# Delta rule of a hybrid block: the same instructions of its slots in another hand-written order on four engines

## The chip, the core and the metric

The kernel runs on one core of one Trainium2 chip. That core has a matrix engine (TensorE; its matmuls are called PE in the profile, its weight loads PEld), a vector engine (DVE), an activation engine (ACT) and GpSimd (POOL). Each runs its own list of instructions strictly in order, and the lists meet only at semaphores. SyncE (SP) starts the DMAs. The metric is the time of one execution on the device in microseconds (us), as the median of repeated runs.

## The reference

Input is x of 4 batches, 512 tokens and 256 channels. Four blocks are added to it one after the other, each behind a layer norm: a gated delta rule (`attn_a`), a mixture of experts with 64 experts and top 8 (`ffn`), causal attention with 16 heads (`attn_b`) and the mixture again. Only the first block matters here. It has 16 key heads and 32 value heads of 128 channels. Its core, for every batch and value head, is

```
def step(state, inp):
    qt, kt, vt, gt, bt = inp
    state = state * jnp.exp(gt)[..., None, None]
    pred = jnp.einsum('bhk,bhkv->bhv', kt, state)
    delta = (vt - pred) * bt[..., None]
    state = state + kt[..., None] * delta[..., None, :]
    out = jnp.einsum('bhk,bhkv->bhv', qt, state)
    return (state, out)
```

Before it q, k, v come out of a projection, a causal convolution with 4 taps and SiLU, and q and k are normalized. After it the output is divided by its root mean square, gated with SiLU(z) and projected back to 256 channels.

## The kernel before, in words

`delta_rule` computes this in chunks of 128 tokens. A unit of work k is one key head and one chunk c of four (c runs fastest, so there are 64 units), for all 4 batches and both value heads that belong to the key head: 8 pairs of batch and value head, handled in two halves, .0 and .1. A unit passes three strands, each in another slot:

- **p** (slot k): the projections q, k, v0, v1, z0, z1 into PSUM banks 6 and 7 (L228), the convolution on DVE (L835: qc, kc_, v0c, v1c with taps .1 to .3, in place in the bank), the gates (L850: qg, kg, v0g, v1g), norms, and transposes (kt, kc, vt0, vt1). Each use of bank 6 or 7 on PE waits until the last reader of the use before it is through (`bank_free`): z0 waits for v1g, z1 for z0's reader, vt1 for kc's.
- **i** (slot k+1): decay factors (POOL D0 at L1010 builds gd, PE D at L553 multiplies, ACT D at L779 takes the exponential et, POOL EB at L1017 scales it), the products of k with k and with q (KK: PE L563, DVE L872 masks them), B (DVE L881), BH, BL and PT (POOL L1025, L1031, L1039), then the inverse of a triangular matrix by doubling: on PE E (L572), P0 to P5 (L585, L590, L594) and T0 to T5 (L610, L623, L628), each level needing DVE (V, a transpose at L894, and P at L900, L903, L905) and ACT (T at L784, L788, L791), then TR0 and TR1 (PE L635, L642), F (PE L650 to L654, DVE L910) and N (PE L662, DVE L916).
- **c** (slot k+2): the part that is sequential over the chunks of a head: the state's products with k (ks) and with q (qs), both at PE L676, then dl (L687), o (L695), s (L704), gt (L712) and out (L720) with their counterparts on DVE (ks L931, qs L939, dl L949, o L957, s L967, ga L974, out L980), ACT (osq L814, gt L819) and POOL (d2 L1046, ss L1057, oz L1069, ro L1077 and L1081). For c = 0 the state is zero: ks and qs have no matmuls there, and the slot is shorter.

What each engine does in a slot stands in the table `ORDER` (from L1086): a list of items "strand name.half" for each of the four engines, gone through once in every slot (`slots`). An item without a half does both. There are 66 slots, the first and last two with strands missing. Nothing but this table sets the order; the semaphore waits belong to the stages themselves and are the same wherever a stage stands. W0 and W1 split the weights of the next head (ACT L489, POOL L493), each in one slot of four.

Of the kernel before, what the change touches and what calls it, by code (L numbers as in the profile page):

```python
# [21 lines left out]
NUM_K, RATIO, D = 16, 2, 128  # L22
# [212 lines left out]
def attn_a(nc, core, w_in, wba_in, rows_in, taps_in, nw_in, wout_in):  # L235
    with ExitStack() as top:
        xh = top.enter_context(nc.sbuf_tensor("a_xh", [P, KT, BATCH * SEQ], F32R))
        xl = top.enter_context(nc.sbuf_tensor("a_xl", [P, KT, BATCH * SEQ], F32R))
        tab = top.enter_context(nc.sbuf_tensor("a_tab", [P, NUM_K, TABW], F32))
        bank = [top.enter_context(nc.psum_tensor(f"a_bank{i}", [P, 512], F32)) for i in range(8)]  # L240
        wr = top.enter_context(nc.sbuf_tensor("a_wr", [P, KT, WCOLS], F32))
        wh = top.enter_context(nc.sbuf_tensor("a_wh", [P, KT, WCOLS], F32R))
        wl = top.enter_context(nc.sbuf_tensor("a_wl", [P, KT, WCOLS], F32R))
        wor = top.enter_context(nc.sbuf_tensor("a_wor", [P, RATIO, HID], F32))
        wo = top.enter_context(nc.sbuf_tensor("a_wo", [P, 2, RATIO, HID], F32))
        nwt = top.enter_context(nc.sbuf_tensor("a_nw", [P, 1], F32))
        norm_transpose(nc, "na_", core, core.x, TILES, xh, xl, bank[0:2])
        factors(nc, core, xh, xl, tab, bank, wba_in, rows_in, taps_in)
        delta_rule(nc, core, top, xh, xl, tab, bank, wr, wh, wl, wor, wo, nwt, w_in, nw_in, wout_in)
# [110 lines left out]
def delta_rule(nc, core, ctx, xh, xl, tab, bank, wr, wh, wl, wor, wo, nwt, w_in, nw_in, wout_in):  # L360
# [10 lines left out]
    kt = sb("kt", [P, RING, BATCH, P])  # L371
# [11 lines left out]
    rk = sb("rk", [P, BATCH])  # L383
# [20 lines left out]
    qs = sb("qs", [P, UNITS, P])  # L404
    d1 = sb("d1", [P, UNITS, P])
    d2 = sb("d2", [P, UNITS, P])
# [3 lines left out]
    ro = sb("ro", [P, UNITS])  # L410
    gt = rn
# [572 lines left out]
    def pool_stage(pool, name, s, halves):  # L984
# [87 lines left out]
        elif name == "ro":  # L1072
# [11 lines left out]


    ORDER = {engine: [item.split() for item in order.replace("\n", " ").split("|")] for engine, order in dict(  # L1086
        tensor="""i D.0|c ks.0|i KK.0|c ks.1|p q|i KK.1|c qs.0|i D.1|p k|c dl.0|c qs.1|c o.0|i E|p v0|i P0|c dl.1|
            i T0|i P1|c o.1|i T1|c s.0|i P2|p v1|i T2|c s.1|i P3|c gt.0|i T3|c out.0|i P4|p sum|i T4|p z0|i P5|
            i TR0|p kt|i T5|c gt.1|p z1|i F.0|i TR1|i F.1|c out.1|p kc|p vt0|i N.0|p vt1|i N.1""",
        vector="""c ks.0|i KK.0|c ks.1|i B.0|i KK.1|p qc.1|c qs.0|p qc.2|p qc.3|i B.1|c dl.0|p qg|c qs.1|p kc_.1|i S|  # L1090
            p kc_.2|i V0|i P0|c o.0|c dl.1|p kc_.3|i V1|i P1|p v0c.1|c o.1|p kg|i V2|p v0c.2|i P2|c s.0|c ga.0|
            p v0c.3|i V3|i P3|p v1c.1|p v0g|p v1c.2|p v1c.3|i V4|i P4|p v1g|p sum|c out.0|c ga.1|i P5|c s.1|
            p z0|i F.0|p kt|i F.1|p z1|i N.0|c out.1|i N.1""",
        scalar="""i D.0|p q|p q0|i D.1|p W1|p k|p qt|p k0|p sqq|p v0|p v00|i T0|c osq.0|p kt_|i T1|c osq.1|p v1|i T2|
            p v10|p v0t|c gt.0|i T3|p W0|p v1t|i T4|p z0|i TR0|i T5|p sqk|c gt.1|i TR1|p z1|p kc|p vt0|p vt1""",
        gpsimd="""i D0.0|p q|p k|i EB.0|i D0.1|i BH.0|i EB.1|i BH.1|c d2.0|p v0|p v1|i PT.0|c d2.1|c ss.0|c oz.0|c ro|
            p W1|c ss.1|c oz.1|i BL.0|p W0|i BL.1|i PT.1|p rk|p sum""").items()}

    def slots(engine, stage, extra, order):
        for t in range(STEPS + 2):  # L1100
# [1063 lines left out]
```

## Time and profile before

| | before |
|---|---|
| median of 3 runs (lowest, highest) | 4185.49 us (4184.86, 4187.77) |
| the profiled execution itself | 4185.21 us |
| its span, first to last instruction | 4183.4 us |
| PE busy | 3860.4 us, 92% |
| DVE busy | 2969.0 us, 71% |
| POOL busy | 2224.9 us, 53% |
| ACT busy | 1910.8 us, 46% |
| mean granted TensorE clock | 0.977 |

The profile is one execution. Busy times of matmuls overlap, since they are pipelined: what counts on PE is the distance from the start of one group to the start of the next, and the idle time of the weight loads. "Waited for" names the engine whose semaphore came last. The delta rule takes from about 110 to 2552 us of the span; what follows is the other three blocks, which the change does not touch.

### The profile page before, as it was taken

What the parts mean: (1) busy time and instruction counts of PE and PEld (TensorE: products, weight loads), DVE (VectorE), ACT (ScalarE), POOL (GpSimd) and SP (SyncE); (2) the same over time, 40 slices, a digit from 0 to 9 for tenths busy, and PEclk for the clock granted to TensorE, in tenths of its full rate; (3) what the DMA queues carried; (4) which work ended last, traced back from release to release, by engine and by line L of the source; (5) the groups of instructions that cost most, each with busy time, mean ns of one, the idle gap of its engine ahead of it and who ended that gap; (6) DMA issues with size and microseconds to landing.
All of it is one profiled execution on the core that took longest, in us unless ns stands there. A gap on an engine that the chain in (4) does not pass through costs nothing. (4 is left out here: it accounts for less than half of the span.)

```text
span 4183.4 us, 114465 instructions
## 1 busy us (share of the span) xinstructions
PE 3860.4 (92%) x44534; PEld 3092.5 (74%) x44534; DVE 2969.0 (71%) x5291; ACT 1910.8 (46%) x4558; POOL 2224.9 (53%) x2594
## 2 busy tenths in 40 slices
PE   4899999999999999999999997999997999799998
PEld 3677777777777777777777775888885554688887
DVE  3688888888888888888888885666554443665565
ACT  1455555555555555555555553323222333333232
POOL 0566666666666666666666664444432221244442
PEclk9899999999999999999999998999998998899999
DMA  1000000000000000000000001322220000232321
GB/s 48 2 12 12 3 12 12 2 12 12 3 12 12 2 12 13 3 12 12 12 3 12 2 3 35 100 92 79 94 62 28 1 1 1 74 101 84 88 78 61
DMA packets 61299, 127.60 MB, mean 31 GB/s; under 512 B 12376, under 2 KB 17368, under 8 KB 58592
## 3 DMA queue, kind: packets, MB, share of 16 engines
q1 hardware_dynamic: 60768, 120.29, 9.2%
q8 instruction: 361, 5.91, 0.6%
q14 instruction: 170, 1.39, 0.1%
HBM read 117.09 MB, written 3.16 MB: 29 GB/s over the span
## 5 line engine op out<-in xcount | busy, mean ns | idle before, releaser
L1529 POOL TENSOR_TENSOR f_il<-f_a,f_ih 128x512 fp32r<-128x512 f32 x264 | 342.6, 1298 | 642.8 <-ACT f_ih L1450 642.8
L835 DVE SCALAR_TENSOR_TENSOR a_bank<-d_raw,d_tabk,a_bank 128x512 f32<-128x512 f32 x768 | 570.5, 743 | 39.1 <-ACT a_bank L738 20.4
L1488 ACT ACTIVATE f_th<-f_bank 128x512 f32<-128x512 f32 x264 | 157.8, 598 | 740.5 <-PE f_bank L228 740.5
L1571 DVE SCALAR_TENSOR_TENSOR f_a<-f_th,f_bank 128x512 f32<-128x512 f32 x264 | 181.6, 688 | 375.2 <-ACT f_th L1488 375.2
L228 PE MATMUL f_bank<-f_xh,f_guh 128*128 128x512 f32 x1024 | 407.6, 398 | 0.0
L228 PE MATMUL f_bank<-f_xl,f_guh 128*128 128x512 f32 x1024 | 404.9, 395 | 0.0
L228 PE MATMUL f_bank<-f_xh,f_gul 128*128 128x512 f32 x1024 | 404.4, 395 | 0.0
L730 ACT ACTIVATE d_raw<-a_bank 128x512 f32<-128x512 f32 x256 | 153.4, 599 | 416.4 <-PE a_bank L228 416.4
L1410 PE MATMUL f_bank<-f_dph,f_il 128*128 128x256 f32 x1024 | 289.5, 283 | 0.0
L1410 PE MATMUL f_bank<-f_dph,f_ih 128*128 128x256 f32 x1024 | 287.8, 281 | 1.7 <-POOL f_il L1529 1.7
L1410 PE MATMUL f_bank<-f_dpl,f_ih 128*128 128x256 f32 x1024 | 289.3, 282 | 0.0
L1017 POOL TENSOR_TENSOR d_gm<-d_et,d_tabk 128x512 f32<-128x512 f32 x128 | 133.1, 1040 | 268.0 <-ACT d_et L779 268.0
L720 PE MATMUL a_bank<-a_wo,d_rn 128*128 128x256 f32 x1024 | 255.8, 393 | 21.2 <-ACT d_rn L819 21.2
L1010 POOL TENSOR_TENSOR d_gd<-cf,d_tabk 128x512 fp32r<-128x512 f32 x256 | 271.5, 1081 | 3.9
L228 PE MATMUL a_bank<-a_xh,a_wh 128*128 128x512 f32 x512 | 229.6, 448 | 15.3 <-POOL a_wl L493 8.9
L1584 DVE TENSOR_TENSOR f_a<-f_a,f_wb 128x512 f32<-128x512 f32 x256 | 218.8, 855 | 23.8 <-POOL f_il L1529 0.9
L228 PEld LDWEIGHTS f_bank<-f_xh,f_gul 128*128 128x128 f32 x1024 | 192.3, 188 | 48.0
L720 PEld LDWEIGHTS a_bank<-a_wo,d_rn 128*128 128x128 f32 x1024 | 186.4, 192 | 49.1 <-ACT d_rn L819 28.6
L228 PEld LDWEIGHTS f_bank<-f_xh,f_guh 128*128 128x128 f32 x1024 | 193.6, 189 | 35.9
L228 PEld LDWEIGHTS f_bank<-f_xl,f_guh 128*128 128x128 f32 x1024 | 193.5, 189 | 35.8
L1025 POOL TENSOR_TENSOR d_bh<-d_gm,cf 128x512 f16<-128x512 f32 x128 | 163.0, 1273 | 101.5 <-DVE d_gm L881 101.5
L746 ACT ACTIVATE d_th<-a_bank 128x512 f32<-128x512 f32 x256 | 151.5, 592 | 121.5 <-DVE a_bank L835 119.4
(306 smaller groups left out, 11497.7 us busy)
## 6 DMA issues: line engine op xcount, KB each, us to landing
f_wb<-f_held SPq DMA_DIRECT2D x512, 128.0 KB, 3.0
f_gur<-in_gu SPq DMA_DIRECT2D x16, 1024.0 KB, 6.2
a_wr<-in_w SPq DMA_DIRECT2D x16, 768.0 KB, 4.3
f_dpr<-in_dp SPq DMA_DIRECT2D x16, 512.0 KB, 7.6
a_wor<-in_wout SPq DMA_DIRECT2D x16, 256.0 KB, 4.6
x<-in_x SPq DMA_DIRECT2D x1, 2048.0 KB, 8.3
f_wb<-f_held SPq DMA_DIRECT2D x8, 256.0 KB, 3.6
out_x<-x SPq DMA_DIRECT2D x1, 2048.0 KB, 7.5
```

Source lines behind the costliest of these rows:

```text
L228: m = nc.tensor.matmul(out, a, b, start=first and n == 0, stop=last and n == 3 * len(parts) - 1)
L720: m = nc.tensor.matmul(cbank[h][:, j * HID:(j + 1) * HID], gt[:, 2 * (HB * h + j) + v, :], wo[:, s.par, v, :], start=v == 0, stop=v == RAT ...
L730: nc.scalar.activation(raw[:, blk, :, TAPS - 1:], b3(pb(name)), ACT.Copy).then_inc(M["raw_ready"].handle, 1)
L746: nc.scalar.activation(th[:, blk % 2, :, :], b3(pb(list(USE)[blk])), ACT.Tanh, scale=0.5).then_inc(M["tanh_ready"].handle, 1)
L835: m = nc.vector.scalar_tensor_tensor(y, raw[:, blk, :, j - 1:j - 1 + P], tap(s.par, blk, j - 1), y, ALU.mult, ALU.add)
L1010: m = nc.gpsimd.tensor_tensor(gd[:, j, :, :], tile_of(core.incl, HU), wide(fact(s.par, s.c, which, HU * h, HU * h + HU), HU), ALU.mult)
L1025: nc.gpsimd.tensor_tensor(bh[:, hs(h), :], bn[:, hs(h), :], tile_of(core.ident, HU), ALU.add).then_inc(M["bh_ready"].handle, 1)
L1410: m = nc.tensor.matmul(bank[6 + j // 2][:, j % 2 * HID:(j % 2 + 1) * HID], a[:, g, cols], b, start=u.first and j % 2 == 0 and n == 0, stop ...
L1488: nc.scalar.activation(th[:, u.n % 2, :], bank[u.n % 2][:, :], ACT.Tanh, scale=0.5).then_inc(M["th"].handle, 1)
L1529: nc.gpsimd.tensor_tensor(il[:, u.n % IRING, :], a3[:, u.n % 2, :], ih[:, u.n % IRING, :].bitcast(F32), ALU.subtract).then_inc(M["il"].han ...
L1571: nc.vector.scalar_tensor_tensor(a1[:, two, :], th[:, two, :], 1.0, bank[two][:, :], ALU.add, ALU.mult).then_inc(M["a1"].handle, 1)
L1584: m = nc.vector.tensor_tensor(a3[:, two, :], a2[:, two, :], wb[:, n % RINGW, :], ALU.mult)
```

## The change

Only the table `ORDER` changes. Every engine runs the same stages, once per slot, in another order.

```
         tensor="""i D.0|c ks.0|i KK.0|c ks.1|p q|i KK.1|c qs.0|i D.1|...
-            i T0|i P1|c o.1|i T1|c s.0|i P2|p v1|i T2|c s.1|i P3|c gt.0|i T3|...
+        tensor="""c ks.0|i D.0|c ks.1|i KK.0|p q|c qs.0|i KK.1|i D.1|...
+            i T0|c s.0|i P1|c o.1|i T1|i P2|p v1|i T2|c gt.0|i P3|c s.1|i T3|...
```

(The first line is the beginning of the old table for TensorE; the two lines with + replace what they show.) The rest of the change, by engine:

- PE: s.0 goes ahead of P1 and o.1; gt.0 goes ahead of P3 and s.1 behind it; TR0 goes ahead of P5; F.0 and F.1 stand together, then out.1, then TR1.
- DVE: ks.0 and ks.1 together at the slot's start, then KK.0, B.0, qs.0, two taps of q, KK.1; kc_.2 and kc_.3 one place earlier, kg ahead of V1; s.0 ahead of V2; v0c.2 with v0c.3 and v1c.1 with v1c.2 side by side; ga.1 and s.1 ahead of P5, kt ahead of F.0; out.0 and out.1 together near the end, ahead of N.
- ACT: kt_ ahead of T0, W1 behind T0, sqq behind v0t, W0 behind gt.1.
- POOL: q's halo ahead of D0.0; d2.0, ss.0 and BL.0 ahead of d2.1; PT.0 behind ro; oz.1 ahead of ss.1; W0 at the slot's end.

Three places in the built programs. PE, from the transposes and N at a slot's end into the next slot (bank 2 and 3 receive N and KK, bank 0 and 1 D, bank 4 and 5 the state products):

```order
L662 MATMUL a_bank3<-d_ut,d_pm 128x128 x4
L553 MATMUL a_bank0<-d_gd,d_later 128x512
L554 MATMUL a_bank0<-d_gd,d_later 128x512
L676 MATMUL a_bank4<-d_st,d_kq 128x256 x2
L563 MATMUL a_bank2<-d_kq 128x256 x2
L676 MATMUL a_bank5<-d_st,d_kq 128x256 x2
```

```order
L662 MATMUL a_bank3<-d_ut,d_pm 128x128 x4
L676 MATMUL a_bank4<-d_st,d_kq 128x256 x2
L553 MATMUL a_bank0<-d_gd,d_later 128x512
L554 MATMUL a_bank0<-d_gd,d_later 128x512
L676 MATMUL a_bank5<-d_st,d_kq 128x256 x2
L563 MATMUL a_bank2<-d_kq 128x256 x2
```

The first fence is before, the second after: ks.0 (bank 4) has moved ahead of D.0, and ks.1 ahead of KK.0. DVE at the same place, before and then after:

```order
L931 SCALAR_TENSOR_TENSOR d_rn<-a_bank4,d_tabk,d_vt 128x128 x4
L872 TENSOR_TENSOR d_kqm<-a_bank2,cf 128x512
L931 SCALAR_TENSOR_TENSOR d_rn<-a_bank5,d_tabk,d_vt 128x128 x4
L881 TENSOR_TENSOR d_gm<-d_gm,d_kqm 128x512
L872 TENSOR_TENSOR d_kqm<-a_bank3,cf 128x512
L835 SCALAR_TENSOR_TENSOR a_bank6<-d_raw,d_tabk,a_bank6 128x512
L939 TENSOR_TENSOR d_qs<-a_bank4,d_tabk 128x512
```

```order
L931 SCALAR_TENSOR_TENSOR d_rn<-a_bank4,d_tabk,d_vt 128x128 x4
L931 SCALAR_TENSOR_TENSOR d_rn<-a_bank5,d_tabk,d_vt 128x128 x4
L872 TENSOR_TENSOR d_kqm<-a_bank2,cf 128x512
L881 TENSOR_TENSOR d_gm<-d_gm,d_kqm 128x512
L939 TENSOR_TENSOR d_qs<-a_bank4,d_tabk 128x512
L835 SCALAR_TENSOR_TENSOR a_bank6<-d_raw,d_tabk,a_bank6 128x512 x2
L872 TENSOR_TENSOR d_kqm<-a_bank3,cf 128x512
```

KK.0 (bank 2) now stands behind both halves of ks, and qs.0 (L939) ahead of the taps. PE in the middle of a slot, from T0 to out.0, without the projection v1 (L228), before and after:

```order
L610 MATMUL a_bank1<-d_pp,d_up 32x32 x32
L585 MATMUL a_bank0<-d_tp,d_bh 32x32 x32
L695 MATMUL a_bank5<-d_d1,d_pt 128x128 x4
L610 MATMUL a_bank1<-d_pp,d_up 32x32 x32
L704 MATMUL a_bank4<-d_d2,d_kt 128x256 x2
L585 MATMUL a_bank0<-d_tp,d_bh 32x32 x32
...
L610 MATMUL a_bank1<-d_pp,d_up 32x32 x32
L704 MATMUL a_bank5<-d_d2,d_kt 128x256 x2
L585 MATMUL a_bank0<-d_tp,d_bh 32x32 x32
L712 MATMUL a_bank4<-cf,d_oo 128x128 x4
L610 MATMUL a_bank1<-d_pp,d_up 32x32 x32
L720 MATMUL a_bank4<-a_wo,d_rn 128x256 x4
```

```order
L610 MATMUL a_bank1<-d_pp,d_up 32x32 x32
L704 MATMUL a_bank4<-d_d2,d_kt 128x256 x2
L585 MATMUL a_bank0<-d_tp,d_bh 32x32 x32
L695 MATMUL a_bank5<-d_d1,d_pt 128x128 x4
L610 MATMUL a_bank1<-d_pp,d_up 32x32 x32
L585 MATMUL a_bank0<-d_tp,d_bh 32x32 x32
...
L610 MATMUL a_bank1<-d_pp,d_up 32x32 x32
L712 MATMUL a_bank4<-cf,d_oo 128x128 x4
L585 MATMUL a_bank0<-d_tp,d_bh 32x32 x32
L704 MATMUL a_bank5<-d_d2,d_kt 128x256 x2
L610 MATMUL a_bank1<-d_pp,d_up 32x32 x32
L720 MATMUL a_bank4<-a_wo,d_rn 128x256 x4
```

Behind T0 (L610) there now stands s.0 (L704), and nothing stands any more between T1 and P2; behind T2 the short gt.0 (L712) stands where the longer s.1 did.

## Rows read from the trace of the kernel before

**Rows 1.** Stages: window, us, busy (x instructions) PE, PEld, DVE, ACT, POOL, clock, DMA.
```profile
110.00:2552.00 2442.00, 2285.46 (x35238) 1857.63 (x35238) 2016.13 (x3719) 1376.15 (x3599) 1609.08 (x1983) 1.00 0.03 8
1488.30:1526.50 38.20, 36.51 (x558) 29.80 (x556) 31.53 (x61) 21.20 (x56) 24.49 (x31) 1.00 0.01 2
1526.50:1563.60 37.10, 33.47 (x546) 26.97 (x542) 30.78 (x55) 21.13 (x57) 23.78 (x30) 1.00 0.01 3
```
**Rows 2.** Waits of the weight loads, 1488.3 to 1526.5: us in total, times, longest.
```profile
PEld a_bank L585 <- ACT d_tp L784: 1.0, 2, 0.7
PEld a_bank L695 <- DVE d_d L949: 0.7, 1, 0.7
PEld a_bank L628 <- DVE d_pm L905: 0.5, 1, 0.5
PEld a_bank L720 <- ACT d_rn L819: 0.4, 1, 0.4
PEld a_bank L546 <- issue: 0.3, 1, 0.3
```
**Rows 3.** Timeline of PE, the slot's start: start us, us, instruction.
```profile
1488.26 0.48 PE L553 MATMUL a_bank<-d_gd,d_later 128*128 128x512 f32 x1
1492.78 1.02 PE L563 MATMUL a_bank<-d_kq 128*128 128x256 f32 x4
1493.64 1.03 PE L676 MATMUL a_bank<-d_st,d_kq 128*128 128x256 f32 x4
1494.31 0.58 PE L553 MATMUL a_bank<-d_gd,d_later 128*128 128x512 f32 x1
```
**Rows 4.** Timeline of DVE, the same slot from its start to v1g.
```profile
1489.93 1.13 DVE L931 SCALAR_TENSOR_TENSOR d_rn<-a_bank,d_tabk,d_vt 128x128 f32<-128x128 f32 x4 [0.53 <-issue]
1492.69 0.69 DVE L881 TENSOR_TENSOR d_gm<-d_gm,d_kqm 128x512 f32<-128x512 f32 x1
1493.84 0.69 DVE L872 TENSOR_TENSOR d_kqm<-a_bank,cf 128x512 f32<-128x512 f32 x1 [0.46 <-PE a_bank L563]
1497.25 0.68 DVE L881 TENSOR_TENSOR d_gm<-d_gm,d_kqm 128x512 f32<-128x512 f32 x1
1502.04 0.42 DVE L900 TENSOR_TENSOR d_pp<-a_bank,ch 128x256 f16<-128x256 f32 x1 [0.31 <-PE a_bank L585]
1511.98 1.64 DVE L835 SCALAR_TENSOR_TENSOR a_bank<-d_raw,d_tabk,a_bank 128x512 f32<-128x512 f32 x2
1514.28 0.69 DVE L850 SCALAR_TENSOR_TENSOR d_v<-d_th,a_bank 128x512 f32<-128x512 f32 x1
```
**Rows 5.** Timeline of POOL: D0.1 in three slots (full, c = 0, and the next).
```profile
1490.68 2.04 POOL L1010 TENSOR_TENSOR d_gd<-cf,d_tabk 128x512 fp32r<-128x512 f32 x2
1528.96 2.67 POOL L1010 TENSOR_TENSOR d_gd<-cf,d_tabk 128x512 fp32r<-128x512 f32 x2
1566.37 2.04 POOL L1010 TENSOR_TENSOR d_gd<-cf,d_tabk 128x512 fp32r<-128x512 f32 x2
```
**Rows 6.** Timeline of DVE: B.0 in the last two of those slots.
```profile
1529.21 1.52 DVE L881 TENSOR_TENSOR d_gm<-d_gm,d_kqm 128x512 f32<-128x512 f32 x1
1568.03 0.93 DVE L881 TENSOR_TENSOR d_gm<-d_gm,d_kqm 128x512 f32<-128x512 f32 x1
```
**Rows 7.** Timeline of PE, the slot's middle and late part.
```profile
1502.95 0.37 PE L610 MATMUL a_bank<-d_pp,d_up 32*32 32x32 f16 x32
1503.86 0.37 PE L585 MATMUL a_bank<-d_tp,d_bh 32*32 32x32 f16 x32 [0.54 <-ACT d_tp L784]
1505.55 1.13 PE L704 MATMUL a_bank<-d_d,d_kt 128*128 128x256 f32 x4
1506.61 0.37 PE L585 MATMUL a_bank<-d_tp,d_bh 32*32 32x32 f16 x32
1511.55 1.99 PE L720 MATMUL a_bank<-a_wo,d_rn 128*128 128x256 f32 x8 [0.31 <-ACT d_rn L819]
1515.16 0.38 PE L228 MATMUL a_bank<-a_wh,a_xh 128*128 128x256 f32 x1
```

More of the change, by code:

```diff
@@ L1086, in delta_rule @@
     ORDER = {engine: [item.split() for item in order.replace("\n", " ").split("|")] for engine, order in dict(
[L1087 to L1097, printed above, removed]
+        tensor="""c ks.0|i D.0|c ks.1|i KK.0|p q|c qs.0|i KK.1|i D.1|p k|c dl.0|c qs.1|c o.0|i E|p v0|i P0|c dl.1|
+            i T0|c s.0|i P1|c o.1|i T1|i P2|p v1|i T2|c gt.0|i P3|c s.1|i T3|c out.0|i P4|p sum|i T4|p z0|i TR0|
+            i P5|p kt|i T5|c gt.1|p z1|i F|c out.1|i TR1|p kc|p vt0|i N.0|p vt1|i N.1""",
@@ new lines, in delta_rule @@
+        vector="""c ks|i KK.0|i B.0|c qs.0|p qc.1|p qc.2|i KK.1|p qc.3|i B.1|c dl.0|p qg|p kc_.1|c qs.1|p kc_.2|i S|
+            p kc_.3|i V0|i P0|c o.0|c dl.1|p kg|i V1|i P1|p v0c.1|c o.1|c s.0|i V2|i P2|c ga.0|p v0c.2|p v0c.3|
+            i V3|i P3|p v1c.1|p v1c.2|p v0g|p v1c.3|i V4|i P4|p v1g|c ga.1|p sum|c s.1|i P5|p z0|p kt|i F.0|
+            p z1|i F.1|c out|i N""",
+        scalar="""i D.0|p q|p q0|i D.1|p k|p qt|p k0|p v0|p v00|p kt_|i T0|p W1|c osq.0|i T1|c osq.1|p v1|i T2|p v10|
+            c gt.0|p v0t|p sqq|i T3|p v1t|i T4|p z0|i TR0|i T5|p sqk|c gt.1|p W0|p z1|i TR1|p kc|p vt0|p vt1""",
@@ L1099, in slots @@
+        gpsimd="""p q|i D0.0|p k|i EB.0|i D0.1|i BH.0|i EB.1|i BH.1|p v0|p v1|c d2.0|c ss.0|i BL.0|c d2.1|c oz.0|c ro|
+            i PT.0|p W1|c oz.1|c ss.1|i BL.1|i PT.1|p rk|p sum|p W0""").items()}
     def slots(engine, stage, extra, order):
```

## The prediction

> **What bounds the kernel now.** I read the stages first. Only the delta rule is touched: 2442 us of the span, at full TensorE clock, so no clock effect is in the sum. A full slot takes 38.3 us and one with c = 0 takes 37.1 [rows 1]; 16 x (3 x 38.3 + 37.1) = 2432 us is nearly all of it. Every slot of a kind looks like the next, so what the change does to one full slot, times 48, and to one short slot, times 16, is the answer. 0.2% (8.4 us, about what a measurement of this kernel can tell from no change) is 0.13 us in each of 64 slots.
>
> In a full slot PE's matmuls cover 36.5 of 38.2 us, but DVE is busy for 31.5 too [rows 1]. The waits of the weight loads come next: 1.0 us for ACT's copy of T (tp), 0.7 for DVE's dl, 0.5 for P5's copy, 0.4 for gt's copy, 0.3 at vt1 [rows 2]. Their sum is 2.9 us, the most that any order could take out of PE's list: 64 x 2.9 = 186 us, the far bound below.
>
> The timelines then show that PE does not set the slot alone. DVE takes up KK.1 at 1493.84, when PE's group that began at 1492.78 is through, and from there to v1g at 1514.28 it runs almost without a gap; the only marked one is 0.31 us before P0 [rows 4]. PE's z0 begins at 1515.16 [rows 7], and z0 needs the bank that v1g reads until 1514.28 + 0.69 = 1514.97. So the slot is: PE to 1493.8, then 20 us of DVE, then z0 and PE's tail. An order that only fills PE's gaps in the middle is caught again at z0.
>
> **The change, part by part** (times on the clock of the slot that begins at 1488.26).
>
> Nothing is added or removed: no instruction, DMA or byte. All terms are waits.
>
> *Slot's start, PE.* ks.0 moves ahead of D.0 and takes its place at about 1488.3 [rows 3]; at 1.03 us for the group and 0.1 for the semaphore DVE can begin ks.0 at 1489.4, not 1489.93 [rows 4]. ks.1 now has D.0 ahead of it: PE at about 1489.6, DVE at 1490.7; then KK.0 at 1491.8 and B.0 at 1492.4 (now 1492.69 [rows 4]). The half microsecond gained is not kept. DVE's next item is qs.0, and PE does it behind q, in the very place that KK.1 has now: 1492.78 to 1493.80 [rows 3]. DVE waits for it until 1493.84. From there to B.1 stand the same five instructions as now in another order (now 3.41 us, 1493.84 to 1497.25 [rows 4]). Term: 0.
>
> *Slot's start, POOL.* D.0 comes about 0.75 us later, so et.0, EB.0 and D0.1 shift by 0.8: D0.1 from 1490.68 [rows 5] to about 1491.5 to 1493.5, right over B.0 at 1492.4. B.0 reads only SBUF. Two rows price that: with c = 0, B.0 begins 0.25 us after D0.1 and takes 1.52 us while POOL's pair stretches from 2.04 to 2.67; in the slot behind it B.0 takes 0.93 and POOL nothing extra [rows 5, 6]. By the first, B.0 ends at 1493.9, POOL at 1494.1. The first costs DVE 0.05 to 0.1 us after 1493.84, and D.1 on PE (1494.31 [rows 3]) has its operand with 0.15 us in hand. If B.0 must wait for all of the pair it ends at 1494.1 to 1494.2: 0.3. If the two miss each other: 0. Bounds 0 to +0.3; I take +0.05, since B.0 comes between POOL's two instructions, as in the 1.52 row.
>
> The Trainium skill, page "SBUF — State Buffer", section "SBUF: two separate sides", says that VectorE with two SBUF inputs and GpSimd share a port as an exclusive lock, held for a whole instruction. The trace agrees with that form: 0.93 is 0.69 plus a short wait for the end of the POOL instruction. By the page B.0 loses all of POOL's second instruction whenever that one is first, which is the rival priced at 0.3 below.
>
> *Slot's middle.* T0 starts at 1502.95 and P1 at 1503.86, of which 0.54 is idle [rows 7]. s.0 goes in there. It needs DVE's o.0, which comes about 0.2 later since one more tap stands ahead: s.0 at 1503.35, and at 1.06 us (1505.55 to 1506.61 [rows 7]) P1 at 1504.4, T1 at 1505.8. But P2 now follows T1 directly and waits for ACT's T1, as P1 waited for T0 (0.91 us start to start): 1506.7, against 1506.61 now. The hole has moved, not gone: +0.1. Behind T2 stands gt.0 (0.66) in place of s.1: P3 comes 0.2 sooner, s.1 then makes T3 0.2 later, but out.0 no longer waits for ACT's gt (0.31 idle [rows 7]): it starts at 1511.35, not 1511.55. PE then leads by 0.2 until z0.
>
> *DVE to v1g.* DVE stands still now 0.31 by the mark (0.39 from start to start) before P0 [rows 4] and 0.07 before dl.1; both waits go, since more DVE work lies ahead of them. New ones: 0.07 for P1, 0.14 for o.1. Two taps of one block side by side cost 0.22 more, because the second waits for the first (1.64 for a pair, 0.75 for one [rows 4]: 0.88 + 0.75); v0c.2 and .3 become such a pair, the v1c pair is only moved: +0.23. Sum -0.46 + 0.21 + 0.23 = -0.02, so v1g stands at 1514.3 as before, z0 at 1515.15, and PE's lead of 0.2 is gone. This is the step on which the forecast rests.
>
> *Slot's end.* TR0 ahead of P5 delays P5's copy by 0.2 to 0.3. T5 behind it waits now for that copy and for ACT's ut from TR0, which end within 0.2 us of each other (0.5 of load wait [rows 2]); ut comes sooner, the copy later: 0. gt.1 no longer waits for s.1: -0.05. F.1 and out.1 ahead of TR1 is the same work; N.0 needs TR1's copy at about 1525.0 and PE reaches it at 1525.2. vt1 still waits for kc's copy (0.3 [rows 2]). kt ahead of F.0 makes F.0 on DVE 0.8 later, but N.0 needs it only 2 us on. Term: -0.05 to +0.1, taken +0.02.
>
> *Once in four slots.* W0 on POOL ends just ahead of D0.0, which then finishes some 0.5 us before D.0, now behind ks.0, wants it. If it were late by as much, 15 x 0.5 = 7.5 us at most. W1 on ACT and POOL falls into slack. Taken 0. *Short slots:* ks and qs give PE nothing to move; 0, bounds -0.1 to +0.1.
>
> **Sum.** Start +0.05, middle and DVE's stretch together -0.02, end between -0.05 and +0.1, taken +0.02: 48 x 0.05 = +2.4 us on the profiled execution's 4185.2 (span 4183.4 and 1.8 around it; the median of the runs is 0.3 above). Forecast 4188 us.
>
> **The rivals.**
>
> *A, the lock bites (slower).* B.0 waits for POOL's whole second instruction in every full slot, and everything behind it on DVE to v1g shifts: 48 x 0.25 to 0.3 = 12 to 14 us, 4199. It decides from the point where B.0's delay passes 1493.84 by more than 0.15. For it: B.0 lands in the middle of the pair; against: in the c = 0 slots B.0 got in between. Chance 0.20.
>
> *B, D.1 late (slower).* gd comes after PE has reached D.1 and the loss goes on through et.1, EB.1 and B.1 to dl and o.0, where PE already waits 0.7 [rows 2]. Price 0.4 a full slot: 48 x 0.4 = 19 us, 4205. It would need POOL 0.5 later than worked out. Chance 0.11.
>
> *C, z0 does not hold PE (faster).* If DVE reaches v1g 0.2 sooner than I have it (the pair of taps hidden, o.1's wait absent), PE keeps the lead behind out.0 and adds gt.1's 0.05: 64 x 0.2 = 13 us, 4172. For it: 1.0 + 0.4 us of waits on ACT [rows 2] do get work put into them. Against: DVE has no gap left there. Chance 0.25.
>
> *D, nothing tells (the forecast).* The holes move and DVE's stretch keeps its length. Chance 0.44.
>
> **How the numbers follow.** Faster by over 0.2%: C, 0.25. Slower by over 0.2%: A and B and a little of D's upper end, 0.33. Within: 0.42. The range takes in C at 4172 with a margin for 0.25 a slot, and A and B up to 4208: 4169 to 4208.
>
> **What would show it.** In the changed profile: full slots of 38.3 to 38.4 us; DVE idle before ks.0 about 0.3 and before qs.0 up to 0.8; the weight loads waiting for tp before P2, no longer before P1, and not before out.0; z0 beginning within 0.1 us of the end of v1g; B.0 (L881) at 0.9 to 1.5 us in half its instances, and D0.1 pairs of 2.6 us in full slots. If z0 begins well after v1g has ended, C's step is the right one; if gd appears among PE's waits in full slots, B's is; if v1g comes 0.25 later with B.0 at 1.5 or more, A's is. Wrong altogether would be full slots outside 38.0 to 38.8.

## The result, and the profile after

| | before | after |
|---|---|---|
| median of the compared runs (lowest, highest) | 4185.17 us (4180.01, 4187.77), 4 runs | 4139.72 us (4136.42, 4147.04), 4 runs |
| ratio after / before, 95% interval | | 0.9895 [0.9878, 0.9912] |
| profiled execution, its span | 4185.21, 4183.4 us | 4147.04, 4145.1 us |
| PE, DVE busy | 3860, 2969 us | 3845, 2968 us |
| mean granted TensorE clock | 0.977 | 0.975 |

The change makes the kernel 45 us (1.1%) faster; forecast was 4188 us, no change, with a range down to 4169. The work is the same, so 38 us less span at 15 us less matmul time is waits taken out of the path.

The stages of the profile after, with the columns of [rows 1]: the whole delta rule, a full slot, a slot with c = 0.

```profile
110.00:2522.00 2412.00, 2275.53 (x35270) 1857.19 (x35271) 2015.94 (x3724) 1357.89 (x3607) 1655.72 (x1986) 0.99 0.03 8
1467.80:1505.50 37.70, 36.33 (x560) 29.76 (x558) 31.81 (x61) 20.89 (x56) 25.82 (x31) 1.00 0.01 2
1655.20:1691.40 36.20, 33.08 (x544) 26.79 (x542) 30.48 (x55) 20.86 (x56) 23.64 (x30) 1.00 0.01 2
```

A full slot went from 38.30 to 37.71 us, a short one from 37.05 to 36.21 (medians, from the end of one N to the end of the next on PE). Summed over 46 full and 16 short slots that is 26.4 + 13.1 = 39.5 us. The last slot with a strand i but no projections grew by 4.0, the stretch ahead of the first N by 1.9, and the part behind the last N, which the change does not touch, was 4.7 shorter. That part lay between 1628 and 1640 us in the profiled executions of all kernels here, so the last term is scatter; small terms are read from slots, not from total times.

Below, "offset" is the time since the slot's start: 1488.23 us before, 1467.82 after, in the slot of [rows 3, 4, 7]. First the middle of that slot on PE in the profile after (start us, us, instruction, idle time before it), which answers to [rows 7]:

```profile
1482.55 0.37 PE L610 MATMUL a_bank<-d_pp,d_up 32*32 32x32 f16 x32
1482.95 1.13 PE L704 MATMUL a_bank<-d_d,d_kt 128*128 128x256 f32 x4
...
1485.39 0.37 PE L610 MATMUL a_bank<-d_pp,d_up 32*32 32x32 f16 x32
1486.31 0.37 PE L585 MATMUL a_bank<-d_tp,d_bh 32*32 32x32 f16 x32 [0.54 <-ACT d_tp L784]
...
1490.88 1.99 PE L720 MATMUL a_bank<-a_wo,d_rn 128*128 128x256 f32 x8
...
1494.22 0.35 PE L623 MATMUL a_bank<-d_pp,d_up 32*32 32x32 f16 x15
1494.56 0.36 PE L228 MATMUL a_bank<-a_wh,a_xh 128*128 128x256 f32 x1
```

s.0 (L704) fills the hole behind T0; the 0.54 us wait for ACT's copy now stands before P2, as forecast. Up to there PE is where it was (T0 at offset 14.7 in both). out.0 has lost its wait and starts at offset 23.06 instead of 23.32, as forecast. But z0 starts at 26.74 instead of 26.93: of PE's lead of 0.26 us, 0.19 is left where the forecast had none.

DVE in the same slot, against [rows 4]:

```profile
1472.08 0.69 DVE L881 TENSOR_TENSOR d_gm<-d_gm,d_kqm 128x512 f32<-128x512 f32 x1
1473.44 0.69 DVE L939 TENSOR_TENSOR d_qs<-a_bank,d_tabk 128x512 f32<-128x512 f32 x1 [0.67 <-PE a_bank L676]
...
1485.50 0.69 DVE L957 TENSOR_TENSOR d_oo<-a_bank,d_qs 128x512 f32<-128x512 f32 x1
...
1493.73 0.69 DVE L850 SCALAR_TENSOR_TENSOR d_v<-d_th,a_bank 128x512 f32<-128x512 f32 x1
```

qs.0 waits 0.67 us in the place where KK.1 waited 0.46: the front gives nothing, as forecast. v1g stands at offset 25.91, not 26.05.

Then the slot's end, before. These rows were not among those of the prediction: T4's last group, T5, gt.1 and z1 on PE, the copy of P5, s.1 and the reader of z0 on DVE.

```profile
1514.88 0.35 PE L623 MATMUL a_bank<-d_pp,d_up 32*32 32x32 f16 x15
...
1518.24 0.41 PE L628 MATMUL a_bank<-d_pm,d_ut 64*64 64x64 f16 x8 [0.29 <-ACT d_ut L796]
1518.72 0.66 PE L712 MATMUL a_bank<-cf,d_oo 128*128 128x128 f32 x4
1519.41 0.35 PE L228 MATMUL a_bank<-a_wh,a_xh 128*128 128x256 f32 x1
...
1517.25 0.69 DVE L905 CAST d_pm<-a_bank 64x512 f16<-64x512 f32 x1 [1.01 <-PE a_bank L594]
1517.97 0.69 DVE L967 TENSOR_TENSOR d_st<-a_bank,d_st 128x512 f32<-128x512 f32 x1
1518.58 0.68 DVE L860 SCALAR_TENSOR_TENSOR d_zg<-d_th,a_bank 128x512 f32<-128x512 f32 x1
```

And after:

```profile
1497.63 0.41 PE L628 MATMUL a_bank<-d_pm,d_ut 64*64 64x64 f16 x8 [0.29 <-DVE d_pm L905]
1497.97 0.66 PE L712 MATMUL a_bank<-cf,d_oo 128*128 128x128 f32 x4
1498.38 0.36 PE L228 MATMUL a_bank<-a_wh,a_xh 128*128 128x256 f32 x1
...
1495.16 0.67 DVE L967 TENSOR_TENSOR d_st<-a_bank,d_st 128x512 f32<-128x512 f32 x1
1496.79 0.69 DVE L905 CAST d_pm<-a_bank 64x512 f16<-64x512 f32 x1 [0.96 <-PE a_bank L594]
1497.52 0.69 DVE L860 SCALAR_TENSOR_TENSOR d_zg<-d_th,a_bank 128x512 f32<-128x512 f32 x1
```

Before, DVE idles 1.01 us for P5, and only then does s.1 and z0's reader. That reader ends at 1519.26, and z1 starts at 1519.41, 0.15 behind it: z1 waits for the bank. gt.1 too waits for s.1 (end 1518.66, gt.1 0.06 behind). After, s.1 is done in the idle time ahead of P5. T5 to gt.1 shrinks from 0.48 to 0.34 us, gt.1 to z1 from 0.69 to 0.41: together 0.42 us a slot, and nothing behind z1 takes it back. In the list of waits of before, the weight loads over the whole delta rule, both stand, z1's under "issue", without the name of its releaser (us in total, times, longest):

```profile
PEld a_bank L228 <- issue: 18.4, 67, 1.9
PEld a_bank L712 <- DVE d_st L967: 8.4, 46, 0.2
```

and after only this is left of them:

```profile
PEld a_bank L228 <- issue: 3.0, 7, 1.0
```

62 of the 67 waits, one in each slot, are z1's: 0.24 us each, 14.7 us in all. "issue" means that the profile shows nothing it waited for; here it was the bank: in every full slot z1 starts 0.15 us behind the end of z0's reader. The list of waits for the one slot of [rows 2] had both lines as well:

```profile
PEld a_bank L228 <- issue: 0.2, 1, 0.2
PEld a_bank L712 <- DVE d_st L967: 0.2, 1, 0.2
```

### The profile page after: what moved, and what is told of

It is laid out like the page before. It is cut to its first block and busy times, and to the rows that moved or that the text cites. A ratio compares the mean times of both kernels' runs of the same rounds, so it can differ in the third digit from the quotient of the medians.

```text
span 4145.1 us, 114416 instructions
## 1 busy us (share of the span) xinstructions
PE 3845.0 (93%) x44534; PEld 3087.7 (74%) x44534; DVE 2967.6 (72%) x5291; ACT 1891.4 (46%) x4558; POOL 2269.7 (55%) x2594
## 3 DMA queue, kind: packets, MB, share of 16 engines
q14 instruction: 169, 1.38, 0.1%
## 5 line engine op out<-in xcount | busy, mean ns | idle before, releaser
L228 PE MATMUL f_bank<-f_xh,f_guh 128*128 128x512 f32 x1024 | 406.4, 397 | 0.0
L228 PE MATMUL f_bank<-f_xl,f_guh 128*128 128x512 f32 x1024 | 404.0, 395 | 0.0
L228 PE MATMUL f_bank<-f_xh,f_gul 128*128 128x512 f32 x1024 | 403.5, 394 | 0.0
L1010 POOL TENSOR_TENSOR d_gd<-cf,d_tabk 128x512 fp32r<-128x512 f32 x256 | 292.2, 1163 | 0.1
L228 PE MATMUL a_bank<-a_xh,a_wh 128*128 128x512 f32 x512 | 230.2, 450 | 15.1 <-POOL a_wl L493 8.9
L228 PEld LDWEIGHTS f_bank<-f_xh,f_gul 128*128 128x128 f32 x1024 | 191.8, 187 | 47.8
L228 PEld LDWEIGHTS f_bank<-f_xh,f_guh 128*128 128x128 f32 x1024 | 192.8, 188 | 35.7
L228 PEld LDWEIGHTS f_bank<-f_xl,f_guh 128*128 128x128 f32 x1024 | 192.8, 188 | 35.6
L2007 DVE TENSOR_REDUCE b_nm<-b_sbank 128x2 f32<-128x1024 f32 (+3 forms) x128 | 105.8, 826 | 143.7 <-PE b_sbank L1769 143.4
L1410 PEld LDWEIGHTS f_bank<-f_dph,f_ih 128*128 128x128 f32 x1024 | 194.5, 190 | 13.8 <-POOL f_il L1529 2.1
```

What stands on the lines that cost most here:

```text
L228: m = nc.tensor.matmul(out, a, b, start=first and n == 0, stop=last and n == 3 * len(parts) - 1)
L1010: m = nc.gpsimd.tensor_tensor(gd[:, j, :, :], tile_of(core.incl, HU), wide(fact(s.par, s.c, which, HU * h, HU * h + HU), HU), ALU.mult)
L1410: m = nc.tensor.matmul(bank[6 + j // 2][:, j % 2 * HID:(j % 2 + 1) * HID], a[:, g, cols], b, start=u.first and j % 2 == 0 and n == 0, stop ...
```

## The experiments

Only `ORDER` differs from kernel to kernel. Slots in us are from each run's trace (medians), ratios are to the kernel before on the same chip. 0.001 of ratio is 4.2 us.

| kernel | ratio [95%] | full slot | c = 0 slot |
|---|---|---|---|
| before | 1 | 38.30 | 37.05 |
| after | 0.9895 [0.9878, 0.9912] | 37.71 | 36.21 |
| b_tail | 0.9951 [0.9938, 0.9963] | 37.89 | 36.64 |
| a_tail_back | 0.9987 [0.9978, 0.9996] | 38.27 | 36.77 |
| b_mid | 1.0265 [1.0250, 1.0280] | 40.28, many 39.6 | 38.40 |
| b_mid_kt | 1.0078 [1.0064, 1.0092] | 39.08 | 36.92 |
| b_mid2 | 0.9954 [0.9941, 0.9966] | 38.08 | 36.74 |
| b_mid_s0 | 1.0001 [0.9992, 1.0010] | 38.33 | 37.09 |
| b_mid_gt | 1.0003 [0.9993, 1.0012] | 38.33 | 37.01 |
| b_mid2_tail | 0.9899 [0.9884, 0.9914] | 37.67 | 36.34 |
| a_front | 0.9913 [0.9900, 0.9927] | 37.71, one in three 38.27 | 36.37 |
| a_front_w0 | 0.9893 [0.9880, 0.9907] | 37.69 | 36.37 |
| a_tr1 | 0.9895 [0.9881, 0.9908] | 37.66 | 36.16 |
| a_best | 0.9889 [0.9875, 0.9902] | 37.67 | 36.15 |

**b_tail: the kernel before, one pair swapped.**

```diff
 DVE of before
-... c ga.1|i P5|c s.1|p z0|...
+... c ga.1|c s.1|i P5|p z0|...
```

> The kernel before with one pair swapped in VectorE's list: s.1 stands ahead of P5's copy, not behind it. Theory 1 (the slot's end): s.1 now falls into VectorE's idle time ahead of P5, so gt.1's bank is free 0.06 us before TensorE comes and z0's gate is read 0.6 us earlier, which frees z1's bank; z1 starts 0.37 us earlier in every slot and nothing behind it catches up: 64 x 0.37 = 24 us, 4161 us. Theory 2 (the middle of the slot is the whole gain, the end follows it): no change, 4185 us. Theory 3 (the slot's start, and the port): no change.

Theory 1 holds. The slot's end in this run, PE and DVE:

```profile
1504.41 0.66 PE L712 MATMUL a_bank<-cf,d_oo 128*128 128x128 f32 x4
1504.82 0.36 PE L228 MATMUL a_bank<-a_wh,a_xh 128*128 128x256 f32 x1
...
1501.98 0.68 DVE L967 TENSOR_TENSOR d_st<-a_bank,d_st 128x512 f32<-128x512 f32 x1
1503.81 0.69 DVE L860 SCALAR_TENSOR_TENSOR d_zg<-d_th,a_bank 128x512 f32<-128x512 f32 x1
```

z1 follows gt.1 by 0.41, as in the profile after, and z0's reader ended at 1504.50, 0.32 ahead: no wait. One swap of two items gives 0.41 us in most slots and 20 us of the 45 by the ratio. The first full slot after each with c = 0 gains only 0.27, and the trace shows why. There ga.1, beside POOL's BL and PT, takes twice the 0.68 us of the third full slot:

```profile
1575.91 1.39 DVE L974 TENSOR_TENSOR d_oo<-d_qs,d_ro 128x512 f32<-128x512 f32 x1
```

So s.1 and P5's copy come late and z0's reader ends at 1579.35. z1 starts at 1579.50, 0.15 behind it: in this slot it still waits for the bank. In the kernel before, ga.1 took 1.38 us there too, but that fell into the idle time ahead of P5.

**a_tail_back: the changed kernel with that pair set back.**

```diff
 DVE of after
-... c ga.1|p sum|c s.1|i P5|p z0|...
+... c ga.1|p sum|i P5|c s.1|p z0|...
```

> The changed kernel with that pair set back: s.1 behind P5's copy on VectorE. Theory 1: z1 waits again, 0.37 to 0.41 us a slot, 64 of them: 4164 to 4166 us. Theory 2: no change, 4140 us. If both kernels' middle matters only because the end no longer waits, the loss is larger, up to the whole 45 us.

The loss was larger than either number: 0.56 us in every slot, 38.27 against 38.30 before. With the changed kernel's other orders in place, all that it gains in a full slot hangs on this pair. To T5 the two traces agree within 0.02 us; then, on PE and DVE:

```profile
1516.66 0.66 PE L712 MATMUL a_bank<-cf,d_oo 128*128 128x128 f32 x4 [0.23 <-DVE d_st L967]
1517.34 0.36 PE L228 MATMUL a_bank<-a_wh,a_xh 128*128 128x256 f32 x1
...
1516.52 0.68 DVE L860 SCALAR_TENSOR_TENSOR d_zg<-d_th,a_bank 128x512 f32<-128x512 f32 x1
```

gt.1 waits 0.23 for s.1, z1 0.14 behind the end (1517.20) of z0's reader. The loss is 0.15 more than b_tail's gain, and the traces show where: PE does TR0 ahead of P5 in the changed kernel, so P5's copy comes 0.14 later than in b_mid2 below (offset 28.97 against 28.83), and with s.1 queued behind that copy, s.1 and z1 come 0.14 later too. With s.1 ahead the order of TR0 and P5 costs nothing (a_best below). No run sets back this pair and that order together.

**b_mid: the kernel before with the changed middle on PE and DVE alone.** On DVE the tap kc_.2 stays behind S here; the changed kernel has it ahead.

```diff
 PE of before
-i T0|i P1|c o.1|i T1|c s.0|i P2|p v1|i T2|c s.1|i P3|c gt.0|i T3
+i T0|c s.0|i P1|c o.1|i T1|i P2|p v1|i T2|c gt.0|i P3|c s.1|i T3
 DVE of before, from S to v1c.3
+kc_.2|kc_.3|V0|P0|o.0|dl.1|kg|V1|P1|v0c.1|o.1|s.0|V2|P2|ga.0|v0c.2|v0c.3|V3|P3|v1c.1|v1c.2|v0g|v1c.3
```

> The kernel before with the middle alone of the changed one, on TensorE (s.0 behind T0, gt.0 and s.1 swapped) and VectorE (kc_.3, kg, s.0 and the taps as in the changed kernel). Theory 2 (the lead that out.0 gains survives z0): 0.19 us in a full slot and 0.4 in a short one, 48 x 0.19 + 16 x 0.4 = 15.5 us, 4170 us. The forecast's step (VectorE's stretch to v1g takes the lead back): 4185 us, z0 within 0.05 us of where it was.

Both expectations missed: 111 us slower. DVE and ACT in the slot's middle:

```profile
1568.45 0.58 ACT L746 ACTIVATE d_th<-a_bank 128x512 f32<-128x512 f32 x1
...
1569.07 0.69 DVE L850 SCALAR_TENSOR_TENSOR d_k<-d_th,a_bank 128x512 f32<-128x512 f32 x1 [1.40 <-ACT d_th L746]
```

DVE's kg, moved forward, waits 1.40 us for ACT's tanh kt_, which still stands behind T0 and osq.0.

**b_mid_kt: b_mid, and kt_ ahead of T0 on ACT.**

```diff
 ACT of b_mid
-p v00|i T0|c osq.0|p kt_|i T1
+p v00|p kt_|i T0|c osq.0|i T1
```

> The kernel before with the changed middle on TensorE and VectorE, as in the run b_mid, and one item more: ScalarE's kt_ ahead of T0 instead of behind osq.0. Theory: b_mid lost 1.7 us a slot only because VectorE reached kg 1.3 us before ScalarE had its tanh (kt_ ended at 17.25 us of the slot), and v1 and the taps behind it slid; with kt_ ahead that wait is gone and the time comes back to 4170 to 4185 us. Rival: the swap of gt.0 and s.1 on TensorE without ScalarE's gt.0 ahead of v0t costs too: it stays above 4230 us.

The wait before kg is gone and the time fell by 78 us by the ratios, but not to the level of before. Both expectations missed again. The rival named PE and ACT for the rest; the trace puts it at POOL:

```profile
1529.01 1.02 POOL L1081 TENSOR_TENSOR d_ro<-d_mo,half_power 128x4 f32<-128x4 f32 x1
...
1530.06 0.69 DVE L974 TENSOR_TENSOR d_oo<-d_qs,d_ro 128x512 f32<-128x512 f32 x1 [0.65 <-POOL d_ro L1081]
```

ga.0 waits for ro in 47 slots, 31.3 us in all, where the run lost 33. POOL ends ro's first half at offset 20.51 here and at 19.27 in b_mid2, where ss.0 no longer stands between d2.1 and oz.0. No run changes POOL alone: b_mid2 moves items of ACT as well.

**b_mid2: the changed middle on all four engines, start and end as before.**

```diff
 as b_mid, kc_.1 ahead of qs.1 and kc_.2 ahead of S on DVE, and
 ACT   +k0|v0|v00|kt_|T0|W1|osq.0|T1|osq.1|v1|T2|v10|gt.0|v0t|sqq|T3
 POOL  +v0|v1|d2.0|ss.0|BL.0|d2.1|oz.0|ro|PT.0|W1|oz.1|ss.1|W0|BL.1|PT.1
```

> The kernel before with the changed middle on all four engines, its slot's start and its slot's end as before. If the lead at out.0 (0.26 us in a full slot) survives z0 and the end follows it: 48 x 0.19 + 16 x 0.3 = 14 us, 4168 us. The forecast's step (VectorE's stretch to v1g takes it back): 4182 to 4185 us.

The lead survives: z0 at offset 26.76, 0.22 us a full slot and 0.31 a short one, 15 us by the slots and 19 by the ratio. The forecast's step is wrong. (On DVE the changed middle is more than kc_.2 and kc_.3 one place earlier: kc_.1 stands ahead of qs.1, kc_.2 ahead of S and kc_.3 ahead of V0.)

**b_mid_s0 and b_mid_gt: b_mid2 with one half of the middle set back.**

```diff
 b_mid_s0, PE   -T0|s.0|P1|o.1|T1|P2    +T0|P1|o.1|T1|s.0|P2
 b_mid_s0, DVE  -o.1|s.0|V2|P2|ga.0     +o.1|V2|P2|s.0|ga.0
 b_mid_gt, PE   -T2|gt.0|P3|s.1|T3      +T2|s.1|P3|gt.0|T3
 b_mid_gt, ACT  -gt.0|v0t               +v0t|gt.0
```

> The run b_mid2 (the changed middle on all four engines, ratio 0.9954) with s.0 back: behind T1 on TensorE, behind P2's copy on VectorE. The prediction's step (filling the hole behind T0 only moves it to P2): the same as b_mid2, or 0.1 us a slot less, 4160 to 4168 us on 4185. Rival (the filled hole is what gives the lead): 0.2 us a slot more, 64 x 0.2 = 13 us above b_mid2, ratio 0.9985.

> The run b_mid2 with the other half back: s.1 ahead of P3 and gt.0 behind it on TensorE, v0t ahead of gt.0 on ScalarE. The prediction's step (out.0 no longer waits for ScalarE's copy of gt, 0.26 us): that wait is back and b_mid2's gain with it, ratio 0.9985 to 1.000. Rival (s.0's move carries it): the same as b_mid2, 0.9954.

Either half alone is worth nothing; in both runs the whole 0.25 us is gone. They lose it on different engines. b_mid_s0, DVE and then PE:

```profile
1508.05 0.42 DVE L900 TENSOR_TENSOR d_pp<-a_bank,ch 128x256 f16<-128x256 f32 x1 [0.35 <-PE a_bank L585]
...
1515.36 0.69 DVE L850 SCALAR_TENSOR_TENSOR d_v<-d_th,a_bank 128x512 f32<-128x512 f32 x1
...
1515.57 0.35 PE L623 MATMUL a_bank<-d_pp,d_up 32*32 32x32 f16 x15
1516.19 0.36 PE L228 MATMUL a_bank<-a_wh,a_xh 128*128 128x256 f32 x1 [0.27 <-DVE d_v L850]
```

PE has its lead at out.0 (offset 23.05) and loses it at z0, exactly as the forecast said: v1g ends at 1516.05 and z0 starts 0.14 later. DVE is late because it waits 0.35 for P2 where s.0 stood. In b_mid_gt the wait for gt's copy is back and PE itself is late:

```profile
1512.87 1.99 PE L720 MATMUL a_bank<-a_wo,d_rn 128*128 128x256 f32 x8 [0.31 <-ACT d_rn L819]
```

There z0 follows T4's last group by 0.28 us, with v1g's end (offset 26.78) 0.19 ahead of it; v1g came later too, since DVE waited for the later P3. So z0 has two conditions, PE's T4 and DVE's v1g, and the trace tells which one holds it: 0.28 behind T4, or 0.14 behind v1g's end. Before, z0 (1515.16) stood 0.28 behind T4 (1514.88) and 0.19 behind v1g's end: PE held it, by 0.05 us. In the changed kernel z0 (1494.56) stands 0.14 behind the end of v1g and 0.34 behind T4: DVE holds it, by 0.06. The change moved both, and had to.

**b_mid2_tail: both gains on the kernel before.** b_mid2 with the pair of b_tail swapped.

> The same with VectorE's s.1 ahead of P5's copy. If the two gains add (0.37 to 0.41 us a slot on top of b_mid2): 24 to 26 us below b_mid2, about 4143 us. If the swap is worth more once the middle is early, as the run a_tail_back says (0.56 us): 36 us below b_mid2. If the changed kernel's other moves (slot's start, TR0 ahead of P5, F and out.1) bring nothing, this run stands within 5 us of the changed kernel's 4140 us.

They add: 0.41 us below b_mid2, 25 us, and in a full slot (37.67) at the changed kernel's level. Middle and one swap are all of the gain there; the new start, TR0 ahead of P5 and the new order of F, out.1 and TR1 give nothing more. A short slot (36.34) stays 0.13 us longer than in the changed kernel.

**a_front and a_front_w0: the changed kernel with the old start, then W0's old place too.**

```diff
 PE of after    -ks.0|D.0|ks.1|KK.0|q|qs.0|KK.1|D.1   +D.0|ks.0|KK.0|ks.1|q|KK.1|qs.0|D.1
 DVE of after   -ks|KK.0|B.0|qs.0|qc.1|qc.2|KK.1|qc.3|B.1
                +ks.0|KK.0|ks.1|B.0|KK.1|qc.1|qs.0|qc.2|qc.3|B.1
 POOL of after  -q|D0.0                               +D0.0|q
 a_front_w0, POOL  -oz.1|ss.1|BL.1|PT.1|rk|sum|W0     +oz.1|ss.1|W0|BL.1|PT.1|rk|sum
 a_front_w0, ACT   -gt.1|W0|z1                        +T3|W0|v1t
```

> The changed kernel with the slot's start of the kernel before on TensorE, VectorE and GpSimd (D.0, ks, KK, qs; D0.0 ahead of q). The forecast's step (the start is worth 0 to +0.05 us a full slot): 4137 to 4140 us, with 1 to 2 us less in the last delta-rule slot, where D.0 no longer stands behind ks.0. Rival: the start is what brings D.1 forward by 0.16 us in the short slots: 16 x 0.16 = 2.6 us more there, 4141 us. If the start were part of the gain in the full slots, over 4145 us.

> The run a_front with one thing more set back: W0 (the split of the next head's weights, on GpSimd and ScalarE, once in four slots) stands where the kernel before has it, not behind sum. In a_front one full slot in four took 38.27 us instead of 37.70. Theory: there GpSimd's W0 holds D0.0 up, and D.0, first on TensorE, waits; in the changed kernel ks.0 ahead of D.0 covers it. Then this run has all full slots at 37.7 and stands 16 x 0.56 = 9 us below a_front (ratio to before 0.989). Rival: the long slots come from something else of the start: same time as a_front (0.991).

Two of three full slots are as in the changed kernel: the start is worth 0 there. The third is 0.56 us longer. POOL and PE of a_front at the start of that slot:

```profile
1429.16 2.37 POOL L493 TENSOR_TENSOR a_wl<-a_wr,a_wh 128x1024 fp32r<-128x1024 f32 x1
1431.48 2.04 POOL L1010 TENSOR_TENSOR d_gd<-cf,d_tabk 128x512 fp32r<-128x512 f32 x2
...
1433.57 0.50 PE L553 MATMUL a_bank<-d_gd,d_later 128*128 128x512 f32 x1 [0.34 <-POOL d_gd L1010]
```

W0 holds D0.0 up, and PE's D.0 waits for it, first in line. In a_front_w0 D0.0 starts at 1426.54, 3.9 us before D.0, and the full slots are all at 37.69. The changed start gains nothing itself, but pays for W0's new place.

The short slots stay 0.16 us longer without the changed start. D0.1 on POOL and D.1 on PE there, in a_front:

```profile
1661.46 2.67 POOL L1010 TENSOR_TENSOR d_gd<-cf,d_tabk 128x512 fp32r<-128x512 f32 x2
1664.18 0.50 PE L553 MATMUL a_bank<-d_gd,d_later 128*128 128x512 f32 x1 [1.32 <-POOL d_gd L1010]
```

and in the changed kernel:

```profile
1657.69 2.48 POOL L1010 TENSOR_TENSOR d_gd<-cf,d_tabk 128x512 fp32r<-128x512 f32 x2
1660.23 0.50 PE L553 MATMUL a_bank<-d_gd,d_later 128*128 128x512 f32 x1 [1.16 <-POOL d_gd L1010]
```

B.0 falls otherwise against POOL's pair, which is stretched 0.19 us less, and D.1 waits for it in either case. B.0 starts 0.14 us behind the pair's start here and takes 1.44 us; in a_front it is 0.25 and 1.52.

**a_tr1 and a_best: F, TR1 and out.1 in the old order; then P5 ahead of TR0 too.**

```diff
 PE of after, a_tr1  -F|out.1|TR1    +F.0|TR1|F.1|out.1
 a_best, besides     -z0|TR0|P5|kt   +z0|P5|TR0|kt
```

> The changed kernel with TensorE's F.0, TR1, F.1, out.1 in the order of the kernel before (TR1 ahead of out.1). Theory: in a slot with projections TR1's copy is needed only by N.0, 0.9 us behind out.1, so nothing changes there; in the last delta-rule slot, which has no projections, TR1's copy comes 2 to 4 us sooner: 4136 to 4138 us. Rival: out.1 ahead of TR1 lets VectorE add it earlier, ahead of N.0, and is worth 0.1 us a slot: 4146 us.

> The changed kernel with TR1 ahead of out.1 (as in a_tr1) and P5 ahead of TR0 on TensorE, as the kernel before has both. Theory: in a slot with projections both orders cost the same; only the last delta-rule slot gets shorter, by 3 us: ratio 0.989, 4137 to 4139 us. Rival: P5 ahead of TR0 brings P5's copy 0.1 us forward and T5 with it, 64 x 0.1 = 6 us more, 4132 us.

The last delta-rule slot, of before, of after and of a_tr1 (columns as in [rows 1]):

```profile
2514.00:2546.20 32.20, 26.50 (x488) 20.80 (x486) 20.05 (x40) 10.38 (x31) 21.16 (x22) 0.95 0.01 3
```

```profile
2476.40:2512.60 36.20, 28.04 (x488) 21.81 (x486) 20.35 (x40) 10.49 (x31) 21.26 (x22) 0.91 0.01 2
```

```profile
2471.60:2505.00 33.40, 26.16 (x488) 20.67 (x485) 19.99 (x40) 10.47 (x31) 21.71 (x22) 0.95 0.01 2
```

The last slot is 2.8 us shorter, as expected, but this is not shown to be TR1's doing alone, since the granted clock differs too (0.91 and 0.95). b_mid2, b_mid_s0 and b_mid_gt all have the slot's end of the kernel before, and their last slots took 32.5, 35.4 and 36.5 us at a clock of 0.95, 0.86 and 0.81. At a like clock (0.90 and 0.91) the slot took 33.4 to 34.6 in b_tail, b_mid and b_mid_kt, with TR1 ahead of out.1, and 35.3 to 36.3 in a_front_w0, a_tail_back and the changed kernel, with TR1 behind: by these the order is worth 1 to 3 us, an estimate. The 0.05 us in the other slots was not expected, nor resolved. In the times neither run can be told from the changed kernel. The rival of a_best fails: T5 still waits 0.29 us, for ACT's copy of TR0 (L796) instead of P5's. Both copies end within 0.2 us of each other in every order, so neither alone brings T5 forward.

## Why the prediction was wrong

Its range, 4169 to 4208, missed 4139.7. Two terms of its sum failed: the slot's end, taken at +0.02 us, gained 0.42 a slot, and DVE's stretch to v1g, taken at -0.02, gained 0.14 and let PE keep its lead. By its own steps:

1. *Slot's start 0:* right in full slots (a_front_w0). In short slots it gave 0.16 us, 16 x 0.16 = 3 us in all, outside the bound of 0.1. The sum left the short slots out altogether (48 x 0.05), though middle and end change there too: they gained 0.84 us each, 16 x 0.84 = 13 us, of which b_mid2 has 0.31 and the swap of s.1 and P5 (b_tail) 0.41.
2. *The lock (rival A), D.1 late (rival B):* wrong. D0.1 and B.0 came when forecast (at offsets 3.31 and 4.26, 1491.5 and 1492.5 on the prediction's clock), but B.0 took 0.69 us in all full slots, and POOL's pair 2.54 instead of 2.04 [rows 5]. B.0 started 0.05 us ahead of POOL's second instruction, which then took 1.54 us instead of 1.04. DVE lost nothing; POOL's next need was later. This agrees with the lock that the Trainium skill states ("SBUF — State Buffer", section "SBUF: two separate sides"), by which whichever starts first keeps the port for its whole instruction; here the one that waited was POOL. In short slots the lock mattered with the other sign.
3. *Middle, PE:* right in each row: hole moved to P2, out.0 0.26 earlier (0.2 was forecast).
4. *DVE to v1g, -0.02, "the step on which the forecast rests":* mis-sized, it measured -0.14. The 0.14 us wait forecast for o.1 did not come: o.1 starts at 1485.50, 0.67 behind the tap ahead of it, where the spacing before was 0.65. That is the size of the difference; the other terms of this sum were not taken apart by runs. After the change z0 is held by v1g as argued (0.14 us behind its end, and in b_mid_s0 too), but v1g itself is earlier. Before, it was PE's T4 that held z0, and v1g could have come 0.05 us later at no cost; the prediction took DVE for the holder there. This was rival C's condition, and C's price, 64 x 0.2 = 13 us, is what b_mid2 measured (15 us by the slots).
5. *Slot's end, -0.05 to +0.1:* the step that failed most. It counted one follower of s.1, gt.1's bank, at 0.05 us. It measured 0.14, and the second, z1 behind z0's reader behind s.1, 0.28: 0.42 us a slot, 64 x 0.42 = 27 us. The rule that z1 waits for z0's reader was written down ahead of the prediction, and the 1.01 us of idle DVE ahead of P5 stood in the timeline. [rows 2] gives five of the ten lines of that slot's waits; those left out (0.7, 0.6, 0.3, 0.2 and 0.2 us) include z1's and gt.1's. So the 2.9 us called "the most that any order could take out" should have been 4.9. Even 2.9 would have allowed the gain; the term's own bounds did not.
6. *W0, taken 0 since ks.0 gives D.0 0.5 us in hand:* right. Without the changed start it cost 0.56 in a slot of four, near the price of 0.5 (7.5 us for 15 heads, 8 measured between a_front and a_front_w0).
7. *ACT and POOL:* of their moves the prediction took up W0 and W1 ("slack") and left out kt_ and POOL's d2.0, ss.0 and oz.1. As a cost that was right, since the lists move together. Without them the same middle on PE and DVE is 111 us (b_mid) and, with kt_ alone moved, 33 us (b_mid_kt) slower than before: in these two runs they are conditions of the gain.
8. *Not priced:* the last slot, which has no projections, took 4 us more in the profiled execution. TR1 behind out.1 and a lower granted clock both stand behind that; the runs do not divide it between them (a_tr1 above).

Outside 38.0 to 38.8 us a full slot the forecast called itself wrong altogether, and it was.

Still open: the last 0.05 us a slot between after and a_tr1, and how the 4 us of the last slot divide between order and clock.

## What to carry to other kernels

When an item is moved in an in-order queue past a waiting one, list all that stands behind the waiting one and who waits for each of those, not only who waits for the moved item; the idle time ahead of a wait is the place for whatever is queued behind it. A wait that the profile puts down to "issue" may be a bank: compare the end of its last reader with the start of its next writer. And where two conditions of one instruction end within 0.1 us of each other, a change that moves only one of them can be worth nothing alone, as b_mid_s0 and b_mid_gt were, so try both together before dropping either.

## What the runs showed of the hardware

- On a clash of B.0 with POOL's pair either can lose. With B.0 0.25 us behind the pair's start it took 1.52 us and the pair 2.67 [rows 5, 6]; with B.0 0.95 us behind it, 0.05 ahead of POOL's second instruction, B.0 took 0.69 and the pair 2.54. Alone they take 0.69 and 2.04.
- From the end of DVE's last reader of a bank to PE's next matmul into it lay 0.14 to 0.15 us wherever z0 or z1 waited for it (before, after, a_tail_back, b_mid_s0), but only 0.06 where gt.1 waited for s.1.
- In the last delta-rule slot, with PE busy for 77 to 84% of it, the mean granted TensorE clock was 0.81 to 0.95 from kernel to kernel, where it was 1.00 in full slots. In b_mid_gt it was at its lower level (0.50, 1.2 GHz) from 2534 to 2540 us; from 2530 to 2533 us, ahead of that, PE was busy for 1.6 of 3 us.
